# An eight-core decoder layer whose weight indices are decoded in pairs of chunks, with the steps of all engines in a new order

**Trace summary.** One profiled execution on the slowest core, in us unless ns is written; L12 is line 12 of the kernel. 1 busy time (PEld: TensorE's weight loads), 2 busy tenths in 40 slices (PEclk: granted clock), 3 DMA queues, 4 the chain that ended last, 5 costly groups with the idle time before them and its releaser, 6 DMA issues.

```text
span 212.0 us, 5465 instructions; the slowest of 8 cores (205.5 to 212.0 us)
## 1 busy us (share of the span) xinstructions
PE 182.8 (86%) x2214; PEld 100.0 (47%) x2214; DVE 146.2 (69%) x351; ACT 112.6 (53%) x204; POOL 50.7 (24%) x51
## 2 busy tenths in 40 slices
PE   0169699999979994999799499999997999999993
PEld 0123254454644453344344155444443788768741
DVE  2988898899896993838899999699996211100202
ACT  2664837576984871531387677757776224230300
POOL 4201767583361000003124200015003013121300
PEclk9999799999999997699999969999999999999999
DMA  4999969979876879319966546100400000000002
GB/s 99 323 305 238 260 147 209 294 169 313 215 214 198 206 157 359 104 35 265 353 233 196 141 103 188 60 5 14 151 0 3 0 0 3 0 3 0 0 0 99
DMA packets 23892, 30.01 MB, mean 142 GB/s; under 512 B 6555, under 2 KB 12315, under 8 KB 23868
## 3 DMA queue, kind: packets, MB, share of 16 engines
q1 hardware_dynamic: 23868, 29.67, 49.7%
HBM read 26.49 MB, written 3.18 MB: 140 GB/s over the span
## 4 chain that ended last, share of the span: by engine, by line
PE 57%; DVE 16%; DMA 10%; ACT 8%; issue 6%; SPq 1%; POOL 0%; DVEq 0%; ACTq 0%
PE fb L1097 25%; PE cb L1108 13%; PE qb L1097 6%; DVE features L876 5%; DMA region<-ctxT 4%; DMA idx_scr<-idx_code 3%; DMA idx_raw<-idx 3%; PE fb L1173 2%; PE qb L1195 2%; PE qb L1184 2%; DVE home L1051 2%; DVE peaks L984 1%; ACT home L773 1%; PE fb L1236 1%; DVE small L1024 1%
## 5 line engine op out<-in xcount | busy, mean ns | idle before, releaser
L1108 PE MATMUL cb<-features,table 128*32 128x512 fp8e5 (+1 forms) x1056 | 64.4, 390 | 1.2 <-DVE features L876 1.2
L876 DVE TENSOR_SCALAR features<-idx_rep,table_sb 128x1024 uint16<-128x1024 uint16 (+1 forms) x132 | 55.5, 474 | 2.4 <-PE cb L1108 2.0
L1108 PEld LDWEIGHTS cb<-features,table 128*32 128x32 f16 x1056 | 25.2, 99 | 35.2 <-issue 5.9
L1097 PE MATMUL fb<-xnT,gate_up_h 128*128 128x256 f16 (+1 forms) x176 | 29.0, 273 | 0.4 <-DVE xnT L1071 0.4
L1097 PE MATMUL fb<-down,xnT 128*128 128x512 f16 x96 | 24.7, 420 | 4.2 <-DVE down L887 2.1
L1077 DVE TENSOR_TENSOR sil<-sil,fb 128x256 f32<-128x256 f32 (+1 forms) x11 | 4.6, 421 | 30.1 <-PE fb L1097 21.9
L1097 PE MATMUL fb<-xnT,gate_up_l 128*128 128x256 f16 (+1 forms) x88 | 24.0, 273 | 0.0
L700 ACT ACTIVATE idx_code<-idx_raw 128x512 uint8<-128x512 int32 (+1 forms) x33 | 19.5, 620 | 4.3 <-DMA idx_raw<-idx 2.8
L642 POOL TENSOR_TENSOR rn<-rn,mhalf 128x24 f32<-128x24 f32 x4 | 18.7, 4683 | 7.6 <-DVE rn L915 7.6
L1097 PEld LDWEIGHTS fb<-xnT,gate_up_h 128*128 128x128 f16 (+1 forms) x176 | 17.4, 100 | 3.4 <-DVE xnT L1071 0.9
L1097 PEld LDWEIGHTS fb<-down,xnT 128*128 128x128 f16 x96 | 10.0, 106 | 18.2 <-issue 9.4
(11 more groups left out here) (133 smaller groups left out, 262.3 us busy)
## 6 DMA issues: line engine op xcount, KB each, us to landing
idx_raw<-idx SPq DMA_DIRECT2D x31, 256.0 KB, 5.3
idx_rep<-idx_scr SPq DMA_DIRECT2D x31, 256.0 KB, 5.1
region<-wqkv SPq DMA_DIRECT2D x4, 512.0 KB, 9.6
idx_scr<-idx_code SPq DMA_DIRECT2D x31, 64.0 KB, 4.4
xa<-xperm SPq DMA_DIRECT2D x4, 256.0 KB, 6.0
home<-wo SPq DMA_DIRECT2D x1, 1024.0 KB, 11.2
home<-sideT SPq DMA_DIRECT2D x1, 1024.0 KB, 8.7
xa<-xnat SPq DMA_DIRECT2D x1, 1024.0 KB, 9.0
```

The costliest lines, as they stand in the source:

```text
L876: V.tensor_scalar(features[:, g % RING, 0:words], idx_rep[:, b % REPS, 0:words], flip_sb[:, m:m + 1], None, ALU.bitwise_xor).then_inc(feat ...
L1097: last = T.matmul(dst, a, b, start=start and n == 1, stop=stop and n == total)
L1108: last = T.matmul(cb[ROWS * q:ROWS * q + ROWS, part, 0:columns], table[:, part, g, :], slot[:, columns * q:columns * q + columns], start=g ...
```

**Starting point.**

- time, median of 3 runs: 214.61 us (214.11 to 215.89)
- the profiled execution: 214.06 us, its span 212.0 us (slowest core; 205.5 to 212.0 over the cores)
- busy share: PE 86%, DVE 69%, ACT 53%, POOL 24%
- chain that ended last: PE 57%, DVE 16%, DMA 10%, ACT 8%, issue 6%
- DMA, the data queue: 23868 packets, 29.67 MB, 49.7% of 16 engines' span
- granted clock, by core: 0.96 to 0.99

**Computes.**

```python
x = x + attn(layernorm(x))            # Wq, Wk, Wv, rotary, sin/cos features of (x/|x|) @ R, q (k v), Wo
x = x + xattn(layernorm(x), side, ctx)
def smooth_quant_linear(x, w):        # xattn: two of these, with silu(gate) * up between them
    s = sqrt(amax_x / amax_w); xs, ws = x / s, w * s
    return round(xs / x_scale) @ round(ws / w_scale).T * x_scale * w_scale.T
def ghost_linear(x, idx, lut):        # the FFN: gate and up [1376, 512], down [512, 1376], 16 levels
    return einsum("bsh,oh->bso", x, lut[idx])
x = x + ghost_linear(silu(gate) * up, down_idx, lut)
```

**Modification.** Two chunks that follow one another make a pair (17, the last of one chunk). `raw`, `compact`, `spill`, `copies` and `features` work on a pair in one operation of double length; the rings have half as many slots of double size (3 of pairs for the copied indices, where it was 5 of single chunks). The host lays the indices out in pairs. `products` and `weight` stay as they are, one chunk at a time, and read the half of the pair that is theirs; the XOR ring is released by the second chunk of a pair. Three small tables of the start move into the buffer `sil`. All five order strings are new. In PE's string, `d` is `products`, `c` `qkv`, `i` `peaks_T` (the first step of the quantized layers), `p`, `q`, `r` `gate`, `up`, `down`; `a` and `b` change places. In DVE's, `k` is `features` and `u` `x1`, the residual behind attention. Left out below are the new letters' tables and the strings of the other engines.

```diff
--- before.py
+++ after.py
@@ -46,10 +46,11 @@
 GU_CHUNKS = 2 * OC
 CHUNKS = GU_CHUNKS + OC
 DEC = 512
-RAWS = 4
-RING = 12
-REPS = 5
-CODES = 4
+PAIRS = -(-CHUNKS // 2)
+RAWS = 2
+RING = 6
+REPS = 3
+CODES = 2
 ROWS = 32
 QUARTERS = P // ROWS
 COPIES = P // ROWS
...
 ORDER = {
...
     "DVE": (
-        "abccdedfghhhhgccdidjklmkkkkkknkoggijkpkkklkknikkkkokkjkqplrnkokksqptikkkkkkkkjkltnokkkkqkkpkkkkkktkkkqkk"
-        "rkkrrtkkkkkkkkkkuuvvkkuwvwsuvxwxwkkkkxxkykzkkkkkAkkkkkBBBBkCCCDDDEEFFFGGGHHEHIIEkkkGkkkkkCHkDIIkkFkkJJkk"
-        "kkkkkkkKKkLLKKxxLLkxxkykzkkJkkAkkkkEEEGBBGGHCkkHDCJFHDGkkkHIIFIkkkkIJJkkkkkKKMMNEkNJJkOkOPPQQQQQQQQQQQRR"
+        "aabbcdefggfggahaijbkkkbklmniokkkkjpfkkklknoqqqfijkkkklnkkoprjkkrsikkkkkplkkkknokkkkpsrkkkrskqskkkktuuvvt"
+        "wuwvuwvxwxxxyzkkAkkkBBBBkkCCCDDDEEEkkkkFCGGHHIkIkkkDGGHIEHIJJkkFkkkKKLLKKxLLxxxJyzJkkAkBCFFFFGGHBIGHDHIG"
+        "IEHJICJDkkEkkKMKFNMOFNOPPQQQQQQQQQQJQRJR"
     ),
     "PE": (
-        "abbccbbddecddfddecfgedddddgfdddddeddgddfdddgdddhhhhiidddiidddddjddddddkkkddllddddllkmnnnniiddiiddddjdddd"
-        "ddddllkkllmnndddddoodppppqqqqqqppqrppprrppqrqqqrrrrrrr"
+        "abaccddaddeaddddceddfddcddddfgddddeddddgfddddeddddgfddgddhhhhiiddiiddjddddddddkkkddddllddddllkmnnnniiddi"
+        "iddjddddlllklmnknddoopppqqpqqqqpprpqqrrrrqpppqqrprrrrr"
     ),
 }
 
@@ -258,16 +258,17 @@
     yield "diagonals", 0, 0
     yield "calibrate", 0, 0
     yield "residual", 0, 0
-    for k in range(CHUNKS):
-        yield "raw", k, 0
-        yield "compact", k, 0
-        yield "spill", k, 0
-        yield "copies", k, 0
+    for p in range(PAIRS):
+        yield "raw", p, 0
+        yield "compact", p, 0
+        yield "spill", p, 0
+        yield "copies", p, 0
         for m in range(GROUPS):
-            yield "features", k, m
-        for m in range(PARTS):
-            yield "products", k, m
-            yield "weight", k, m
+            yield "features", p, m
+        for k in range(2 * p, min(2 * p + 2, CHUNKS)):
+            for m in range(PARTS):
+                yield "products", k, m
+                yield "weight", k, m
 
 
 
@@ -278,6 +279,10 @@
 
 def chunk_columns(k):
     return KD * WIDTH[k // 2] if k < GU_CHUNKS else D
+
+
+def pair_columns(p):
+    return chunk_columns(2 * p) * min(2, CHUNKS - 2 * p)
 
 
 
@@ -325,8 +330,8 @@
         down_h, down_l = (down[:, a * OC * D:(a + 1) * OC * D].rearrange("p (o n) -> p o n", o=OC) for a in range(2))
         wo_h = sb("wo_h", [P, KD, D], F16)
         wo_l = sb("wo_l", [P, KD, D], F16)
-        gate_up_h = sb("gate_up_h", [P, GU_CHUNKS, DEC], F16)
-        gate_up_l = sb("gate_up_l", [P, GU_CHUNKS, DEC], F16)
+        gate_up_h = sb("gate_up_h", [P, 2 * KD * HID], F16)
+        gate_up_l = sb("gate_up_l", [P, 2 * KD * HID], F16)
         bias_h = sb("bias_h", [P, NQKV + D], F16)
         ones2 = sb("ones2", [P, P], F16)
         quarter_h = sb("quarter_h", [P, P], F16)
@@ -340,12 +345,9 @@
         solve_sb = table_sb[:, P + LUT:P + LUT + GROUPS * LUT].rearrange("p (g n) -> p g n", g=GROUPS)
         cal_sb = table_sb[:, P + LUT + GROUPS * LUT:P + LUT + GROUPS * LUT * 5 // 4].bitcast(U8).rearrange("p (g n) -> p g n", g=GROUPS)
         flip_sb = table_sb[:, P + LUT + GROUPS * LUT * 5 // 4:TABLE_WORDS].bitcast(U16)
-        lut_terms = sb("lut_terms", [P, GROUPS, LUT], F32)
         lut_left = sb("lut_left", [P, LUT], F32)
         lut_cal = sb("lut_cal", [P, LUT], F16)
         lut_group = sb("lut_group", [P, 2, GROUPS], F32)
-        block_diag = sb("block_diag", [P, ROWS], F32)
-        cal_table = sb("cal_table", [P, GROUPS, ROWS, COPIES], F16)
         phalf = sb("phalf", [P, KD], F32)
         mhalf = sb("mhalf", [P, HQK], F32)
         rn = sb("rn", [P, 2, HQK], F32)
@@ -361,6 +363,9 @@
         home = sb("home", [P, 5632], F32)
         hT = home[:, 0:OC * OWN].bitcast(F16).rearrange("p (a o s) -> p a o s", a=2, o=OC)
         sil = sb("sil", [P, 2, OWN], F32)
+        cal_table = sil[:, 0, :].bitcast(F16).rearrange("p (g r c) -> p g r c", g=GROUPS, r=ROWS)
+        lut_terms = sil[:, 1, 0:GROUPS * LUT].rearrange("p (g n) -> p g n", g=GROUPS)
+        block_diag = sil[:, 1, GROUPS * LUT:GROUPS * LUT + ROWS]
 
 
         region = sb("region", [P, 7168], F32)
@@ -390,11 +395,11 @@
         after_attention = region[:, 0:5120]
 
 
-        features = sb("features", [P, RING, QUARTERS * DEC // 2], U16)
+        features = sb("features", [P, RING, QUARTERS * DEC], U16)
         table = sb("table", [P, PARTS, GROUPS, ROWS], F16)
-        idx_raw = sb("idx_raw", [P, RAWS, DEC], I32)
-        idx_code = sb("idx_code", [P, CODES, DEC], U8)
-        idx_rep = sb("idx_rep", [P, REPS, QUARTERS * DEC // 2], U16)
+        idx_raw = sb("idx_raw", [P, RAWS, 2 * DEC], I32)
+        idx_code = sb("idx_code", [P, CODES, 2 * DEC], U8)
+        idx_rep = sb("idx_rep", [P, REPS, QUARTERS * DEC], U16)
 
         def tiles(a, dt=F32):
             a = a if dt == F32 else a.bitcast(dt)
@@ -434,7 +439,7 @@
         mix_psum = qb[:, 1, :].rearrange("p (t h c) -> p t h c", t=T8, h=H)
 
 
-        idx_scr = nc.dram_tensor("idx_scr", (CHUNKS, P * DEC), U8, kind="Internal").ap()
+        idx_scr = nc.dram_tensor("idx_scr", (PAIRS, P * 2 * DEC), U8, kind="Internal").ap()
         vscr = nc.dram_tensor("vscr", (TILES, 4, HKV, DH, DH), F32, kind="Internal").ap()
 
         const_in, wo_in, table_in = sem("const_in"), sem("wo_in"), sem("table_in")
@@ -488,14 +493,19 @@
         block = ctx.enter_context(nc.Block())
 
 
+        def gate_up_chunk(part, k):
+            columns = chunk_columns(k)
+            first = DEC * (k - k % 2) + columns * (k % 2)
+            return (gate_up_h, gate_up_l)[part][:, first:first + columns]
+
         def weight_target(k, part):
             if k < GU_CHUNKS:
-                return (gate_up_h, gate_up_l)[part][:, k, 0:chunk_columns(k)], P
+                return gate_up_chunk(part, k), P
             o = k - GU_CHUNKS
             return (down_h, down_l)[part][0:WIDTH[o], o, :], WIDTH[o]
 
         def gate_up(part, m, w):
-            return (gate_up_h, gate_up_l)[part][:, 2 * m + w, 0:KD * WIDTH[m]].rearrange("p (k n) -> p k n", k=KD)
+            return gate_up_chunk(part, 2 * m + w).rearrange("p (k n) -> p k n", k=KD)
 
         def ffn_bank(n):
             return fb[:, n % 4, :]
@@ -515,26 +525,26 @@
         @block.sync
         def _(sp):
 
-            def load_idx(k):
-                if k >= RAWS:
-                    sp.wait_ge(compact_ready, k - RAWS + 1)
-                columns = chunk_columns(k)
-                sp.dma_start(idx_raw[:, k % RAWS, 0:columns], idx[k, :, 0:columns]).then_inc(idx_in[k % RAWS], 16)
-
-            def spill(k):
-                sp.wait_ge(compact_ready, k + 1)
-                columns = chunk_columns(k)
-                sp.dma_start(idx_scr[k, 0:P * columns].rearrange("(p n) -> p n", p=P),
-                             idx_code[:, k % CODES, 0:columns]).then_inc(spilled[k % CODES], 16)
-
-            def replicate(k):
-                sp.wait_ge(spilled[k % CODES], 16 * (k // CODES + 1))
-                if k >= REPS:
-                    sp.wait_ge(features_ready, GROUPS * (k - REPS + 1))
-                columns = QUARTERS * chunk_columns(k)
-                sp.dma_start(idx_rep[:, k % REPS, 0:columns // 2].bitcast(U8),
-                             idx_scr[k, 0:ROWS * columns].rearrange("(r n) -> r n", r=ROWS).unsqueeze(1).broadcast_to(
-                                 [ROWS, COPIES, columns])).then_inc(rep_in[k % REPS], 16)
+            def load_idx(p):
+                if p >= RAWS:
+                    sp.wait_ge(compact_ready, p - RAWS + 1)
+                columns = pair_columns(p)
+                sp.dma_start(idx_raw[:, p % RAWS, 0:columns], idx[p, :, 0:columns]).then_inc(idx_in[p % RAWS], 16)
+
+            def spill(p):
+                sp.wait_ge(compact_ready, p + 1)
+                columns = pair_columns(p)
+                sp.dma_start(idx_scr[p, 0:P * columns].rearrange("(r n) -> r n", r=P),
+                             idx_code[:, p % CODES, 0:columns]).then_inc(spilled[p % CODES], 16)
+
+            def replicate(p):
+                sp.wait_ge(spilled[p % CODES], 16 * (p // CODES + 1))
+                if p >= REPS:
+                    sp.wait_ge(features_ready, GROUPS * (p - REPS + 1))
+                columns = QUARTERS * pair_columns(p)
+                sp.dma_start(idx_rep[:, p % REPS, 0:columns // 2].bitcast(U8),
+                             idx_scr[p, 0:ROWS * columns].rearrange("(r n) -> r n", r=ROWS).unsqueeze(1).broadcast_to(
+                                 [ROWS, COPIES, columns])).then_inc(rep_in[p % REPS], 16)
 
             def load_x(m):
                 sp.dma_start(xa[:, m, :], xperm[P * m:P * m + P, :]).then_inc(x_in[m], 16)
@@ -696,7 +706,7 @@
                     act.wait_ge(idx_in[b % RAWS], 16 * (b // RAWS + 1))
                     if b >= CODES:
                         act.wait_ge(spilled[b % CODES], 16 * (b // CODES))
```

(54 more changed lines are left out.)

**Estimate beforehand.** The prediction had PE and DVE shared with index decoding up to about 165 us, DVE pacing the quantized layers. Second half -8, first half +5, transfer waits -1 made -4 us: 210.8 us, range 206.0 to 216.5.

**After the run.** Change in run time: +6.6%.

The changed kernel took 228.74 us (median of 4 runs, 228.25 to 229.18), the kernel before 214.94 us beside it: 1.066 times as long, with a 95% interval of 1.063 to 1.070. It is 14 us slower, where 210.8 us were forecast.

The account below looks back on a forecast made before the run.

Parts of the forecast that it names:

- DVE has 0.11 us less to do for each two XORs: On DVE, a 2,048-column XOR was to take about 0.73 us where two of 1,024 cost 0.84, some 7 us in all.
- 9.2 us of products move into the first half: Ahead of peaks_T, PE does 10 more products steps; its idle time takes only some 4 us, so the half grows about 5.
- 8 us come off the quantized layers: From 105 to 165 us, XORs behind the first x1 shrink from 29.4 to 19.7 us; 8 of 9.5 us come off.
- The FFN hardly changes: Behind about 165 us only the matmuls of the FFN remain, and they were to hardly change.
- Half as many transfers shorten waits by 1 us: On the chain, waits like a 5.04 us spill and the 7.78 us ctxT load were to shorten by 1 us.
- The other side, 218 us: PE takes all 9.2 us ahead of 105 us, second half gives back only 6: about 218 us; slower overall got 0.19.

**Why the prediction was wrong.**

**The main cause.** The slowdown is mostly the new order's, in the attention stage, where PE is the limit: between the first `qkv` and the first `wo` matmul the median core took 89.8 us where it had taken 73.4. That 16.4 us can be summed from the records of the matmuls (medians over the cores). Ten more `products` steps at 0.92 us are 9.2 us. PE's idle time in the stage grew from 6.4 to 11.1 us, 4.7 more. Time lost to a granted clock of 0.5 (1.2 instead of 2.4 GHz) grew from 2.6 to 5.1 us, 2.6 more with the rounding. Together 16.5 us. The same sum closes where the parts differ: with the new order on single chunks the stage took 12.2 us more, for 9.2 + 2.4 + 0.9; with one 1 MB load moved in the changed kernel it took 12.7 us more, for 9.2 + 1.8 + 1.7. The new order alone, on single chunks, took 225.1 us, 1.054 times the kernel before, against 1.066 with pairs: it carries some 11 of the 14 us.

**The stops.** The added idle time is PE waiting for its own instructions: gaps of over 0.3 us inside a group of like matmuls without a wait made a median of 2.8 us of attention before and 9.0 us after, while other waits shrank. PE stopped at the same matmul on all eight cores, for 3.2 to 5.5 us after the 594th and 3.7 to 4.7 us after the 1,102nd; at the first a 16 KB packet of instructions had come only behind 3 MB of bulk loads, and at both PE ran on 1.3 to 1.6 us after that packet. With only the 1 MB load of xnat moved two steps back the first stop fell to 0.7 us, attention got 3.7 us shorter, and the kernel took 220.7 and 224.7 us in its two undisturbed executions, where it had taken 228.7. The groups ahead of both stops are `score` and `mix`, 64 matmuls in 1.0 us each, while a products step takes 0.92 us for 16: where two such groups stand together, PE uses up 128 matmuls in 1.9 us, less than a fetch takes behind a backlog; that these groups are needed for a stop fits, but no run varied them. Late in each long stop or right behind it the clock fell to 0.5, for 3.4 or 6.8 us. The Trainium skill, "Runtime: NRT & Kernel Launch", section "Instruction fetch mechanics", says that an engine's instructions are fetched in blocks of 16 KiB, 256 instructions, over a DMA queue of its own, at a cost that is "mostly hidden". The blocks agree: 17 packets, 0.28 MB on the profile's page of either kernel, and the stops lie 127 matmuls or multiples of it apart, 254 instructions with a weight load for each. That the cost is hidden doesn't hold in this stage.

**Step by step.**

- *DVE has 0.11 us less to do for each two XORs, some 7 us in all.* Right, and more: 55.5 us became 46.7. Two XORs of 1,024 columns had a median of 478 ns each and one of 2,048 columns 746 ns, so that one fixed part of 210 ns goes. The Trainium skill, "VectorE: DVE Perf Modes", section "The TRN2 errata", speaks of a fixed extra latency for each instruction with its source in SBUF; the trace agrees in that there is a fixed part, these 210 ns, and can't tell how much of it is the extra.
- *9.2 us of products move into the first half, some 4 us of PE's idle time take them, and it grows by 5 us.* This is the step that failed. I took idle time in a PE-bound stage as room for more matmuls. Of its 6.4 us 2.8 were stops for instructions, which other matmuls don't fill, and the new order added to them: none of the 9.2 us was absorbed, 4.7 us of idle time and 2.6 us of lost clock came on top, and the stage grew by 16.4 us.
- *8 us come off the quantized layers, as DVE sets their pace.* The direction was right and the size was not: 73.9 to 70.5 us, 3.4 us, and with the 1.4 to 2.7 us that a granted clock of 0.81 took from this profile still no more than about 6. DVE's busy time in that stage fell by only 4.6 us (66.4 to 61.8), for I had counted XORs by a letter in the string, ahead of `x1`, and not by the stage: some 2.6 us of XORs and a 2.3 us reduction stand ahead of that letter, but run once `wo` has begun.
- *The FFN hardly changes.* It took 45.8 us for 43.2. Only two `products` steps stand behind the last product of the quantized layers where there were six, PE was busy for only 5.8 of the 10 us from 170 us on, and the FFN began at half clock; the matmuls' busy time in it grew by 2.2 us, about what the lower clock took. The longer FFN stands in every run with the new order (44.9 to 45.8 us) and in none with the old (43.2 us).
- *Half as many transfers shorten waits by 1 us.* By the stages, wrong in sign. The spill and the ctxT load that I named are gone from the chain, but each transfer of a pair is twice as long, and with the order held equal pairs made attention 4.2 us longer (89.8 for 85.6). In the new order on single chunks the first stop was 2.4 us and the last 2.8 us, with pairs 4.2 and 4.2 us. These are medians over cores of runs at different times, so the size is rough.
- *The other side, 218 us, by PE taking all 9.2 us in full.* The right direction and 10 us too little: it had the matmuls but not the stops and the clock.
- *The start* wasn't in the sum. It took 15.4 us for 13.9, and 14.9 to 15.3 in every other changed kernel; with the tables loaded first again it took 15.1, so most of that 1.5 us stays open.

**What the pairing does.** It isn't most of what made this kernel slow, but it doesn't pay either. On the new order it adds about 1.2% (1.066 for 1.054). In the old order it took 237.3 us: six slots of the XOR ring are one and a half pairs, and from 90 us on DVE waited 18.1 us for products and PE's weight loads 13.3 us for XORs; with eight slots these waits were 3.6 and 6.7 us and the time 223.8 us. Whether the coarse steps or the lack of room made it isn't told apart, as eight slots are more room too. Either way it points to a reason for the new order, products done as early as possible to free the ring, but no run shows that intent. What the ten products steps cost by themselves, without the stops, is the sum above and not a run: moving both large loads only moved a stop to another fetch (224.8 us).

**What to carry to other kernels.**

Idle time on the limiting engine is no room until each gap has a name. A gap inside a group of matmuls with no wait in it, at the same matmul on every core, was a late instruction fetch here; look for the instruction packet at its end, and at the loads issued just ahead of it, and when one is moved, at where the next fetch falls. When buffers are made twice as long and half as many, count the ring in what frees it: here one and a half units made two engines take turns where three units had not. And count moved work by stage in the trace, not by its place in an order string.

**What the runs showed that I had not expected.**

- PE's instruction fetches are held up by the kernel's own bulk loads: up to 5.7 us of idle PE from one packet of 16 KB, though the packet itself took about 1 us.
- Moving one load by two steps, 1 MB of 30, took 4 to 8 us off a kernel of 229 us.
- Filler work ahead of a long run of matmuls may be worth something by itself: in the new order, with four fewer `products` steps just ahead of it, the FFN lost 2.6 us, as it began at a granted clock of 0.5. No run put the filler back alone.
